# Vision-tower kernel, final stage: LayerNorm statistics used two pipeline slots further on, from four buffers

**Profile.** The page is one execution under the profiler, slowest core; times in us unless marked ns, Lnnn a source line. Parts: engine busy times, 40 slices in busy tenths (PEclk is TensorE's granted clock), DMA queues, the critical chain, the costliest instruction groups (busy, mean ns, idle before and its releaser), DMA issues. The chain is left out here.

```text
span 3264.0 us, 87490 instructions
## 1 busy us (share of the span) xinstructions
PE 2908.2 (89%) x27838; PEld 2139.8 (66%) x27838; DVE 2224.9 (68%) x6024; ACT 1998.9 (61%) x3650; POOL 1591.9 (49%) x1822
## 2 busy tenths in 40 slices
PE   8789999999999999999999999999999957872785
PEld 8746666677666666866666677666666757761553
DVE  7647777777777776867777778777776757767100
ACT  6447777665677775657777666777775667750221
POOL 0245555335455541635555235555542278862577
PEclk9869999989999997989999989999997978875897
DMA  9433333202333330123333202333330001111243
GB/s 333 156 76 84 84 89 83 70 9 47 79 88 83 84 90 24 29 50 89 84 84 88 65 9 57 87 86 88 85 85 2 2 18 46 46 51 5 59 67 33
DMA packets 210642, 227.89 MB, mean 70 GB/s; under 512 B 53920, under 2 KB 196094, under 8 KB 210430
## 3 DMA queue, kind: packets, MB, share of 16 engines
q1 hardware_dynamic: 198840, 216.40, 27.0%
q0 software_dynamic: 11264, 8.66, 2.0%
q10 hardware_dynamic: 326, 0.15, 0.0%
HBM read 50.18 MB, written 17.51 MB: 21 GB/s over the span
## 5 line engine op out<-in xcount | busy, mean ns | idle before, releaser
L1035 DVE TENSOR_REDUCE negmax<-ps 99x4 f32<-99x792 f32 x1024 | 1005.7, 982 | 264.2 <-PE ps L738 258.3
L579 ACT ACTIVATE probs<-ps 99x792 f32<-99x792 f32 x1024 | 848.0, 828 | 342.7 <-PE ps L725 314.4
L725 PE MATMUL ps<-Q,K 49*99 49x198 f32 x4096 | 453.2, 301 | 64.1 <-ACT probs L579 59.6
L782 PE MATMUL ps<-probs,V 99*32 99x198 f32 (+1 forms) x8192 | 475.0, 351 | 0.0
L725 PEld LDWEIGHTS ps<-Q,K 49*99 49x99 f32 x4096 | 266.4, 167 | 231.4 <-ACT probs L579 105.3
L738 PE MATMUL ps<-K,Q 48*99 48x198 f32 x4096 | 378.9, 264 | 10.7 <-DVE negmax L1035 7.7
L478 POOL CAST hi<-xqk 128x396 fp32r<-128x396 f32 x256 | 132.9, 519 | 510.3 <-ACT xqk L558 500.9
L738 PEld LDWEIGHTS ps<-K,Q 48*99 48x99 f32 x4096 | 273.2, 168 | 25.2 <-DVE negmax L1035 14.5
L782 PEld LDWEIGHTS ps<-probs,V 99*32 99x32 f32 (+1 forms) x8192 | 221.5, 113 | 102.4 <-issue 5.8
L480 POOL TENSOR_TENSOR lo<-xqk,hi 128x396 fp32r<-128x396 f32 x256 | 268.0, 1047 | 20.6
L906 PEld LDWEIGHTS ps<-wfc,hid 128*99 128x99 f32 x2048 | 235.9, 166 | 33.1 <-issue 17.2
(11 more groups left out here) (246 smaller groups left out, 5690.3 us busy)
## 6 DMA issues: line engine op xcount, KB each, us to landing
Q<-hi SPq DMA_DIRECT2D x512, 99.0 KB, 3.3
K<-hi SPq DMA_DIRECT2D x512, 99.0 KB, 3.5
xt<-in_x SPq DMA_DIRECT2D x16, 2352.0 KB, 9.5
Q<-lo SPq DMA_DIRECT2D x256, 99.0 KB, 3.5
K<-lo SPq DMA_DIRECT2D x256, 99.0 KB, 3.5
out_dram<-h SPq DMA_DIRECT2D x64, 98.0 KB
table<-r_g SPq DMA_DIRECT2D x64, 98.0 KB
Q<-mT SPq DMA_DIRECT2D x256, 6.2 KB
```

Of the source, the lines that this page charges most:

```text
L579: act.activation(probs[:, 2 * g:2 * g + 2, :], ps[0:R, 0:2, 0:2 * W], ACT.Exp, scale=SCALE).then_inc(probs_ready, 1)
L725: last = pe.matmul(ps[0:R, o, t * W:(t + 1) * W], K[rows, b, c, im * W + t * R:im * W + (t + 1) * R], Q[rows, b, c, im * W:(im + 1) * W], ...
L782: last = pe.matmul(ps[32 * i:32 * i + 32, 4, c * W:(c + 1) * W], V[0:rows_k, b, im * 2 + tk, hd, :], probs[0:rows_k, im * HEADS + hd, tk * ...
L1035: dve.tensor_reduce(negmax[:, im, :, :, c].rearrange("p t o -> p o t"), ps[0:R, 2:4, 0:2 * W].rearrange("p o (t c) -> p o t c", t=2), AX.X ...
```

**Starting point.**

| | us |
|---|---|
| median of 3 runs | 3251.24 |
| lowest and highest | 3246.65, 3260.91 |
| the profiled execution | 3265.7 |
| its span in the trace | 3264.0 |
| final stage, first statistics to last centring | 2608.2 to 2919.2 |

**Computes.**

```python
h = tower(x)                                  # conv embedding, 4 layers of attention and MLP
h = layernorm(h, norm_w, norm_b)              # "norm"
u = _layernorm(h)                             # "unit"
dist2 = maximum(sq[:, :, None] + sq[:, None, :] - 2 * einsum('bse,bte->bst', u, u), 0)
h = h + einsum('bst,bte->bse', softmax(exp(-dist2)), u)     # "turn", "kernel", "mix"
g = _layernorm(h)                             # "final"
logits = g.reshape(-1, D) @ Wr                # "route"
h = h + experts(g, logits, W1, b1, W2, b2)    # top 1024 rows for each of 8 experts
```

**Patch.** Each LayerNorm's statistics are now applied two slots after they are taken instead of one. `mv` and `rstd` have four buffers instead of two. "norm" takes its statistics two slots earlier and is itself a slot earlier (lags 10 and 8 instead of 8 and 7), "unit" takes its statistics a slot earlier (7 instead of 6); "final" and "route" move back by a slot. The pipeline runs slots -10 to 33 instead of -8 to 32. Every operation stays on its engine and keeps its size; the semaphore counts and buffer numbers follow the new distances. Left out of the diff below are hunks that only do this for the stores, ScalarE's "unit" and TensorE's "route".

```diff
--- before
+++ after
@@ -1257,9 +1257,9 @@
             stats = sb("r_stats", [R, 3, 4, 6])
-            mv = sb("r_mv", [R, 2, 3, 4, 2])
+            mv = sb("r_mv", [R, 4, 3, 4, 2])
             var = sb("r_var", [R, 3, 4])
-            rstd = sb("r_rstd", [R, 2, 3, 4])
+            rstd = sb("r_rstd", [R, 4, 3, 4])
             yn = sb("r_yn", [R, 2, 4, D])
             yw = sb("r_yw", [R, 4, D])
             u = sb("r_u", [R, NU, 4, UW])
...
@@ -1292,28 +1292,36 @@
-            LAGS = {"norm_stats": 8, "norm": 7, "unit_stats": 6, "unit": 5, "turn": 4, "kernel": 3, "mix": 2,
-                    "final_stats": 1, "final": 0, "route": -1}
+            LAGS = {"norm_stats": 10, "norm": 8, "unit_stats": 7, "unit": 5, "turn": 4, "kernel": 3, "mix": 2,
+                    "final_stats": 1, "final": -1, "route": -2}
             LNS = (("norm", 0), ("unit", 1), ("final", 2))
-            FIRST = -8
+            FIRST = -10
             def slots(engine, body):
                 def on(k):
                     return {n for n, lag in LAGS.items() if 0 <= k + lag < PAIRS}
-                for k in range(FIRST, 1):
+                for k in range(FIRST, 2):
                     body(k, k % 4, on(k))
-                loops = (PAIRS - 9) // 4
+                loops = (PAIRS - 12) // 4
                 with engine.Fori(0, loops) as q:
                     for j in range(4):
-                        body(q * 4 + (j + 1), (j + 1) % 4, on(1))
-                for k in range(loops * 4 + 1, PAIRS + 1):
+                        body(q * 4 + (j + 2), (j + 2) % 4, on(2))
+                for k in range(loops * 4 + 2, PAIRS + 2):
                     body(k, k % 4, on(k))
+            def upto(n):
+                return min(n, PAIRS) if type(n) is int else n
             def wait(engine, s, n):
                 if type(n) is not int or n > 0:
                     engine.wait_ge(s, n)
+            def wide(row):
+                return row[:, :].rearrange("p (a d) -> p a d", a=1).to_broadcast([R, 4, D])
             @block.sync
             def _(sp):
...
@@ -1350,50 +1358,48 @@
                 pool.wait_ge(consts, 1)
                 pool.wait_ge(rows_in, 48)
-                def wide(row):
-                    return row[:, :].rearrange("p (a d) -> p a d", a=1).to_broadcast([R, 4, D])
                 def body(k, j, on):
                     if "final" in on:
-                        wait(pool, g_ready, k)
-                        wait(pool, rstd_ready, k - FIRST)
+                        n = k - 1
+                        wait(pool, g_ready, n)
+                        wait(pool, rstd_ready, k - FIRST - 1)
                         pool.sem_inc(passed, 1)
-                        pool.tensor_tensor(xc[:, :, :], h[:, bass.ds(k * 4, 4), :], mv[:, (j + 1) % 2, 2, :, 0:1].to_broadcast([R, 4, D]),
+                        pool.tensor_tensor(xc[:, :, :], h[:, bass.ds(n * 4, 4), :], mv[:, (j + 2) % 4, 2, :, 0:1].to_broadcast([R, 4, D]),
                                            ALU.subtract).then_inc(centred, 1)
-                        wait(pool, g_saved[j % 2], (k - j % 2) * 32)
-                        wait(pool, gT_ps, k - 1)
-                        pool.wait_ge(centred, k + 1)
-                        pool.tensor_tensor(g[:, j % 2, :, :], xc[:, :, :], rstd[:, (j + 1) % 2, 2, :].rearrange("p (t a) -> p t a", a=1)
+                        wait(pool, g_saved[(j + 1) % 2], (n - (j + 1) % 2) * 32)
+                        wait(pool, gT_ps, n - 1)
+                        pool.wait_ge(centred, n + 1)
+                        pool.tensor_tensor(g[:, (j + 1) % 2, :, :], xc[:, :, :], rstd[:, (j + 2) % 4, 2, :].rearrange("p (t a) -> p t a", a=1)
                                            .to_broadcast([R, 4, D]), ALU.mult).then_inc(g_ready, 1)
                     if "norm" in on:
-                        n = k + 7
+                        n = k + 8
                         wait(pool, normed, n)
                         pool.wait_ge(yn_ready, n + 1)
-                        pool.tensor_tensor(yw[:, :, :], yn[:, (j + 1) % 2, :, :], wide(wnorm), ALU.mult).then_inc(weighted, 1)
+                        pool.sem_inc(passed, 1)
+                        pool.tensor_tensor(yw[:, :, :], yn[:, j % 2, :, :], wide(wnorm), ALU.mult).then_inc(weighted, 1)
                         pool.wait_ge(weighted, n + 1)
-                        pool.sem_inc(passed, 1)
                         pool.tensor_tensor(h[:, bass.ds(n * 4, 4), :], yw[:, :, :], wide(bnorm), ALU.add).then_inc(normed, 1)
                     if {"norm_stats", "unit_stats", "final_stats"} & on:
                         n = k - FIRST + 1
                         wait(pool, rstd_ready, n - 1)
                         pool.wait_ge(mv_ready, n)
-                        pool.tensor_tensor(var[:, :, :], mv[:, j % 2, :, :, 1], eps_t[:, :, :], ALU.add).then_inc(var_ready, 1)
-                        wait(pool, yn_ready, k + 7 if type(k) is not int else min(k + 7, PAIRS))
-                        wait(pool, u_ready, k + 5 if type(k) is not int else min(k + 5, PAIRS))
-                        wait(pool, sq_ready, k + 5 if type(k) is not int else min(k + 5, PAIRS))
-                        wait(pool, g_ready, k)
+                        pool.tensor_tensor(var[:, :, :], mv[:, j % 4, :, :, 1], eps_t[:, :, :], ALU.add).then_inc(var_ready, 1)
+                        wait(pool, yn_ready, upto(k + 7))
+                        wait(pool, u_ready, upto(k + 4))
+                        wait(pool, sq_ready, upto(k + 4))
+                        wait(pool, g_ready, k - 2)
                         pool.wait_ge(var_ready, n)
-                        pool.tensor_tensor(rstd[:, j % 2, :, :], var[:, :, :], mhalf[:, :, :], ALU.pow).then_inc(rstd_ready, 1)
+                        pool.tensor_tensor(rstd[:, j % 4, :, :], var[:, :, :], mhalf[:, :, :], ALU.pow).then_inc(rstd_ready, 1)
                 slots(pool, body)
             @block.scalar
             def _(act):
                 def body(k, j, on):
                     if "route" in on:
-                        act.wait_ge(gT_ps, k)
-                        wait(act, logit_ps, k - 1)
+                        act.wait_ge(gT_ps, k - 1)
+                        wait(act, logit_ps, k - 2)
                         act.activation(gT[:, :], ps[:, 6, 0:W2], ACT.Copy).then_inc(gT_ready, 1)
                     if "kernel" in on:
...
@@ -1413,13 +1419,13 @@
                         act.activation(uT[:, j % 2, :], ps[:, 0, 0:W2], ACT.Copy).then_inc(uT_ready, 1)
                         act.activation(uT2[:, j % 2, :], ps[:, 0, 0:W2], ACT.Square).then_inc(uT2_ready, 1)
                     if "norm" in on:
-                        n = k + 7
-                        act.wait_ge(shift_ready, k - FIRST)
+                        n = k + 8
+                        act.wait_ge(shift_ready, n + 1)
                         wait(act, weighted, n - 1)
                         act.sem_inc(passed, 1)
                         for t in range(4):
-                            last = act.activation(yn[:, (j + 1) % 2, t, :], h[:, bass.ds(n * 4 + t, 1), :].rearrange("p a d -> p (a d)"), ACT.Identity,
-                                                  scale=rstd[:, (j + 1) % 2, 0, t:t + 1], bias=shift[:, (j + 1) % 2, 0, t:t + 1])
+                            last = act.activation(yn[:, j % 2, t, :], h[:, bass.ds(n * 4 + t, 1), :].rearrange("p a d -> p (a d)"), ACT.Identity,
+                                                  scale=rstd[:, (j + 2) % 4, 0, t:t + 1], bias=shift[:, j % 2, 0, t:t + 1])
                         last.then_inc(yn_ready, 1)
                     if "kernel" in on:
                         for im in range(2):
...
@@ -1491,32 +1497,31 @@
             @block.vector
             def _(dve):
                 dve.wait_ge(consts, 1)
+                dve.wait_ge(rows_in, 48)
                 def body(k, j, on):
                     slot = k - FIRST + 1
                     lns = [(name, i) for name, i in LNS if name + "_stats" in on]
-                    applies = [name for name, i in LNS[:2] if name in on]
-                    if applies:
-                        dve.wait_ge(rstd_ready, slot - 1)
-                        if type(k) is not int or k > FIRST + 2:
-                            wait(dve, yn_ready, k + 6 if type(k) is not int else min(k + 6, PAIRS))
-                            wait(dve, u_ready, k + 4 if type(k) is not int else min(k + 4, PAIRS))
-                        dve.scalar_tensor_tensor(shift[:, (j + 1) % 2, :, :], mv[:, (j + 1) % 2, 0:2, :, 0], -1.0, rstd[:, (j + 1) % 2, 0:2, :],
+                    if {"norm", "unit"} & on:
+                        dve.wait_ge(rstd_ready, slot - 2)
+                        wait(dve, yn_ready, upto(k + 7))
+                        wait(dve, u_ready, upto(k + 4))
+                        dve.scalar_tensor_tensor(shift[:, j % 2, :, :], mv[:, (j + 2) % 4, 0:2, :, 0], -1.0, rstd[:, (j + 2) % 4, 0:2, :],
```

(36 more changed lines are left out.)

**After the run.** Change in run time: -0.48%.

| | before | after |
|---|---|---|
| median of 20 runs, us | 3256.91 | 3245.05 |
| lowest and highest, us | 3246.65, 3272.7 | 3217.98, 3258.93 |
| the profiled execution, us | 3265.7 | 3234.03 |
| its span, us | 3264.0 | 3232.0 |
| final stage, first statistics to last logits copy, us | 315.3 | 300.0 |

The ratio of the two means is 0.9952 with a 95% interval of 0.9932 to 0.9972: the kernel is 0.5% faster, about 16 us (9 to 22 by the interval; the medians in the table differ by 11.9). The single runs spread over more than that, so the stage itself, read from one trace of each kernel, is the sharper measure. It is 15.3 us shorter. The two profiled spans differ by 32 us, but 17.1 of these lie ahead of the stage (its first statistics start at 2608.2 and 2591.1), where the two programs are the same, and nothing behind it (340.5 and 340.9 us).

What follows compares the result with a forecast made beforehand. The prediction took a loop through GpSimd, VectorE and ScalarE to bound full slots, and GpSimd's queue after the change. Centrings at -20 us and filling at +3 to +4 made about -16 us: 3235 us, range 3220 to 3250.

Steps and rivals of the forecast that it cites:

- the filling: Slots before the first centring: two or more added, each falling from 7.4 to about 5.3 us; together +3 to +4 us.
- the loop power, shift, yn, weight multiply, next power: Final stage, full slots: longest loop, through GpSimd's power, VectorE's shift, ScalarE's yn and GpSimd's weight multiply to the next power.
- the two waits on it: Final stage: VectorE's 25.4 us for rstd and GpSimd's 10.9 us for yn, in 160 us, should nearly go.
- the second wait: Final stage: GpSimd's wait for yn, 10.9 us in 160 us, some 18 slots, should nearly go.
- GpSimd's queue then sets the slot: Final stage, full slots: with both waits nearly gone, GpSimd's own queue bounds the slot, at 7.9 to 8.05 us.
- the wait for yn: Full slots: without GpSimd's wait for yn, 0.6 us a slot, a slot falls from about 8.65 to 8.05 us.
- GpSimd's wait for mv: Full slots: if part of this 5.6 us wait also goes, a slot takes 7.9 us.
- The centrings: Final stage: 32 centring starts, 23 full slots of 8.0 us plus 48 us draining, 232 against 252.6 us, so -20 us.
- The rival of the prediction: Final stage: VectorE's stretched instructions hold up mv, slot stays near 8.65 us, kernel about 3256 us; within 0.5% had chance 0.44.

**Why the prediction held, and which of its terms did not.**

**The measured outcome.** The kernel went to 0.9952 of its time (0.9932 to 0.9972) and the changed stage from 315.3 to 300.0 us. The cause of the gain is the two-slot distance: VectorE's shift no longer waits for GpSimd's newest power. With that wait put back, and everything else of the change kept, the stage took 326.4 us against 284.8 without it, both with VectorE's loop moved by 185 instructions that do nothing, so that no gap followed its jumps. Of these 41.6 us, 18.7 lie in the filling and are the wait alone. In the 20 slots of the loop the wait cost 17.9 us, and there most of it can be something else: the shift starts just behind GpSimd's centring and takes 0.65 or 0.83 us longer, 15.7 us in 20 slots. The gain came out at 15.3 us and not at twice that because VectorE stood still for 3.45 to 3.64 us after every jump back of its loop, as the change happened to place it. Moving the loop by 16 instructions that do nothing took this gap away, brought the stage to 283.6 us and the kernel to 0.9881 of the kernel before (0.9832 to 0.9931).

The balance by stage: the new lags and slots with the wait for the newest power kept +11.1 us (326.4 against 315.3; this includes the 185 idle instructions, which cost 2.3 us in the filling, 57.6 against 55.3, and the longer shift), that wait taken out -41.6 us, the gaps after jumps +15.2 us (300.0 against 284.8; +16.4 against the 283.6 us of the loop moved by 16). The sum is -15.3.

**Right: what bounded a slot.** The prediction named the loop power, shift, yn, weight multiply, next power, and said that the two waits on it nearly go. The wait of the shift for the power, 29.3 us over the stretch of the loop's 20 slots, went to none, and the 2.1 us ahead of the weight multiply vanished from the filling slots. In the loop the second wait did not go: GpSimd stood idle ahead of the weight multiply for 12.9 us before and 19.8 after, and for 7.7 us in 22 slots with the loop moved by 16.

**Right in size, in slots without the gap: that GpSimd's queue then sets the slot.** The prediction said 7.9 to 8.05 us for a full slot. With the loop moved by 16 the slots take 7.6 us where GpSimd never stops, and 8.6 where it stands about 1 us ahead of the weight multiply, together 157.9 us for 20, which is 7.9 each. The way there was another. A full slot before took 8.9 us (177.4 for 20) and not the 8.65 that the prediction had worked out, and of the 1.0 us a slot only 0.3 came from the wait for yn, on which it had put 0.6. Another 0.3 came from GpSimd's wait for mv (5.6 us before, none now), of which the prediction counted a part at most, and 0.3 from its short waits ahead of the centring, which needed the newest power (5.5 us before, none now), at which it had nothing. That the 7.9 us came out is in part luck.

**Wrong: that this holds for the loop as changed.** The centrings were to shrink by 20 us and shrank by 13.8 (252.6 to 238.8). The 20 slots of the loop took 177.4 us before and 176.1 after: the loop gained 1.3 us. Each of the four turns behind a jump had two slots of 7.6 to 8.6 us, but also one of 11.0 and one of about 9.5. The prediction treated a slot as the same wherever it stands in the loop, and so had no term for the jump. In this loop the trace before had a gap of 0.03 us after the jump. The price of a jump with a gap stood elsewhere in the same trace: VectorE's jumps back to the top of the long loop over the layers, at 803.56 and 1414.54 us, are followed by 3.2 and 3.4 us before its next instruction, and the instruction queue moves packets there too. What that trace couldn't show is that the new loop would fall among these. Four gaps of 3.6 us cost 18.2 us in the loop (176.1 against 157.9 with the loop moved by 16), 4.5 us a jump: the slot behind the gap is late too. The other 12.5 of the 13.8 us were gained outside the loop, in the slots behind it, which have no jump and of which two fewer carry the "norm" work, now in the filling.

**Wrong in sign: the filling.** Up to the first centring it was to grow by 3 to 4 us and shrank by 2.0. The size of a filling slot was about right (5.3 said, 5.1 to 5.2 measured in six, 5.8 to 7.5 in the four behind them). The forecast does not follow from its own terms: eight slots that fall by 2.1 us are -16.8, three more slots of 5.3 are +15.9, together -0.9 us. And the first of the added slots is cheaper still, as "norm" isn't yet applied there: the first two powers of the changed kernel start 2.6 us apart.

**So the total was right by two misses that cancel, and that is luck.** The forecast of 16 us was +3.5 and -20; measured were -2.0, -13.8 and +0.5 behind the last centring, together -15.3. The 3245 us measured lie 10 us above the 3235 forecast, inside the range: 6 us of that are that the kernel before came out at 3257 us over 20 runs and not at the 3251 of the first three.

**The rival of the prediction** was that VectorE, packed closer, holds up mv and eats the gain. The wait of GpSimd for mv was indeed still 5.6 us in four occurrences, 1.4 us each, in the four slots behind the jumps; before the change it stood in the slots behind the jumps too. With the loop moved by 16 GpSimd waited for mv in no slot, though the slots were then the shortest of all. So the gain was eaten by the gaps and not by the packing.

**What the gap is.** In a turn of the changed kernel's loop the instruction queue moved five packets of 8,192 bytes, in one of the kernel before none. With VectorE's loop alone written out, so that it has no jump, and the loops of the other engines kept, the stage took 285.0 us: it is VectorE's jump, and its code is fetched anew behind it. The Trainium skill, Runtime: NRT & Kernel Launch, Instruction fetch mechanics, states that most engines hold 32 KiB of instructions, and that a taken jump to a page outside the window held has to fetch that page before execution goes on. The trace agrees: about 3.5 us after the jump, with packets in every turn only in the kernels that have the gap.

Whether a loop has the gap depends on its place. The loop of the kernel before, 267 instructions, had none at its own place nor 69 instructions further on, at the start of the changed loop. The changed loop, 270 instructions, had the gap at its own place and 128 further on, and none 16 or 185 further on. Blocks of 128 instructions fit all six, when a loop that touches three blocks runs on and one that touches four has the gap. The same section gives blocks of 16 KiB, 256 instructions. The measurement differs from it and decides: packets are half that size, and a move by 128 instructions kept the gap where blocks of 256 would have removed it. By the section's figures an instruction takes 64 bytes and a packet of 8,192 bytes holds 128 of them, an estimate. Three blocks of the loop and one fetched ahead would just fill 32 KiB; that too is an estimate from the page's figure, and no run shows what the buffer holds.

**Left open.** The changed loop was not made shorter by the three instructions that it grew by. Where a block starts was fitted to the six places and not observed by itself, and blocks of 64 or 32 instructions would fit them too. What the two-slot distance is worth in a full slot, apart from the shift's coming just behind the centring, was not measured by itself.

**What to carry to other kernels.**

When a change removes the wait at the top of a software-pipelined slot, price the loop's jump as a term of its own: look in the trace at the first slot of each iteration, at the gap behind the jump, at the gaps behind jumps of other loops of the same engine, and at instruction packets that recur in every iteration. A loop body that fits by a few instructions can stop fitting when it or the code ahead of it grows; here 16 instructions that do nothing, on one engine, were worth 16.4 us, more than the change itself had brought. And split a gain by stretch (filling, loop, draining) before believing a total that agrees.

**What the hardware showed that was not expected.**

The price of the jump: 0.03 us at one place of VectorE's loop, 3.44 to 3.64 us at another, for the same instructions.

Who holds up whom between VectorE and GpSimd also shifted. The shift, with two inputs in SBUF, took 166 to 169 ns in every slot before the change; in the slot at 2779.50 us it started 0.06 us ahead of GpSimd's centring, and VectorE's next instruction took 1.01 us instead of 0.16. With the wait for the newest power put back in the changed kernel, the centring starts first (2768.86 us, the shift 0.07 us later), and the shift's median is 998 ns, about the length of that centring (1042 ns). The Trainium skill, SBUF — State Buffer, Who interferes with whom, states that a VectorE instruction with two SBUF inputs contends with a GpSimd instruction that reads SBUF, and that the order of issue decides which of them is blocked; this trace agrees.
